# Count banks in one layout, evacuated in pairs, and another split of the nodes between dense and gathered work

## The edit

Every count bank now has the layout "source, then node", whatever the grain, so matmuls of grain 1 or 2 write PSUM with a stride of four elements, and ScalarE copies two banks with one instruction, in runs of four elements on both sides. TensorE waits for free banks in pairs. 68 half-blocks are counted, not 56; from the 24th on a body counts four of them. The dense nodes become 2560, 2560 and 4352, so the first gathered tiles become 683, 683 and 907, and the number of bodies goes from 47, 42 and 46 to 44, 44 and 41 (the last turn of layer 2 holds one body). A layer 0 unit fills five PSUM banks, not four, and has three buffers in every turn; its tail is 18 bodies, not 16. Working buffers of the step preparation are laid out more closely; that part of the diff and the odd last body in the engines' loops are cut here.

```diff
@@ -41,10 +41,10 @@
...
 QUAD = 4
-HBS = 56
+HBS = 68
 PAIR = 2 * HB
-DENSE = (32 * HB, 44 * HB, HBS * HB)
-FIRST = (623, 723, 827)
+DENSE = (40 * HB, 40 * HB, HBS * HB)
+FIRST = (683, 683, 907)
 BODIES = [-(-(TILES - f) // n) for f, n in zip(FIRST, PER_BODY)]
...
@@ -81,17 +81,17 @@
...
 STEP_PAD = NCH * P
-assert all(sum(caps_of(hb)) % SLOTS == 0 for hb in range(HBS)) and STEP_PAD <= STEPS
+assert all(sum(caps_of(hb)) % SLOTS == 0 for hb in range(HBS)) and STEP_PAD <= 16 * P
 TABLE_BODIES = 2
-COUNT_LOOPS = ((8, 24), (24, HBS))
-FIRST_TAIL = TABLE_BODIES + 2 + 3 + sum((b - a) // 2 for a, b in COUNT_LOOPS)
+COUNT_LOOPS = ((8, 24, 2), (24, HBS, 4))
+FIRST_TAIL = TABLE_BODIES + 2 + 3 + sum((b - a) // n for a, b, n in COUNT_LOOPS)
 TAIL = BODIES[0] - FIRST_TAIL
-FULL_TURNS = 2
-FIRST_BUFFERS = PARTS
+FIRST_BUFFERS = PARTS - 1
+UNIT_TURNS = UNITS // FIRST_BUFFERS
 FIRST_UNIT_WORDS = DENSE[0] + 4 * IN_C
-assert HBS % 4 == 0 and all((b - a) % 4 == 0 for a, b in COUNT_LOOPS) and 2 * TAIL == W
+assert HBS % 4 == 0 and all((b - a) % 4 == 0 for a, b, _ in COUNT_LOOPS) and UNITS % FIRST_BUFFERS == 1 and 2 * UNIT_TURNS == W and TAIL > UNIT_TURNS
...
@@ -102,7 +102,7 @@
...
 OWN_TURN = CHUNKS // len(OWN_AT)
-assert all(b % 2 == 0 and b // 2 > END_TURN for b in BODIES[1:]) and OWN_TURN > PASS_TURN and OWN_TURN < END_TURN
+assert all(b // 2 > END_TURN for b in BODIES[1:]) and OWN_TURN > PASS_TURN and OWN_TURN < END_TURN
 assert (LAST_UNITS - 1) % TURN_UNITS < TURN_UNITS - 1 and CHUNKS % len(OWN_AT) == 1
...
@@ -261,12 +262,14 @@
...
+        rest2 = [ring[:, PER_BODY[2] + b, :] for b in range(max(PER_BODY) - PER_BODY[2])] + [late_rest[:, :]]
+        assert len(rest2) == TURN_UNITS and HID == 2 * OUT_C
         units_of = [[unit_parts(words, DENSE[0], IN_C) for words in first_buffers]]
...
             nodes = HB * PASS_HBS[layer]
-            words = nodes + 4 * width
+            words = nodes + (4 if layer == 1 else 2) * width
             assert TURN_UNITS * words <= PADDED
-            units_of.append([unit_parts(area[:, b * words:(b + 1) * words], nodes, width) for b in range(TURN_UNITS)])
+            units_of.append([unit_parts(area[:, b * words:(b + 1) * words], nodes, width, None if layer == 1 else rest2[b]) for b in range(TURN_UNITS)])
...
@@ -405,11 +408,9 @@
...
-            if isinstance(turn, int) and turn < FULL_TURNS:
-                return turn * PARTS + g
             if g == PARTS - 1:
                 return None
-            unit = turn * (PARTS - 1) + (FULL_TURNS + g)
+            unit = turn * FIRST_BUFFERS + g
             return None if isinstance(turn, int) and unit >= UNITS else unit
...
@@ -491,21 +492,26 @@
...
                 at += 1
-            for a, b in COUNT_LOOPS:
+            for a, b, n in COUNT_LOOPS:
                 steps = 4 * sum(caps_of(a))
                 with eng.Fori(0, (b - a) // 4) as t:
-                    for half in range(2):
-                        body(t * 2 + (at + half), two(a, t * steps + (STEP_BASE[a] + half * steps // 2), t * 2 + (a // 2 + half), half))
-                at += (b - a) // 2
+                    if n == 2:
+                        for half in range(2):
+                            body(t * 2 + (at + half), two(a, t * steps + (STEP_BASE[a] + half * steps // 2), t * 2 + (a // 2 + half), half))
+                    else:
+                        caps = quad_caps(a)
+                        body(t + at, lambda g: counting(range(QUADS_HB), t * steps + (STEP_BASE[a] + g * steps // 4), t * 4 + (a + g),
+                                                        g // 2, caps, grain_of(a), g % 2))
+                at += (b - a) // n
             assert at == FIRST_TAIL
...
                 return lambda g: tail(g, turn)
-            for turn in range(FULL_TURNS + 1):
+            body(at, tail_of(0))
+            with eng.Fori(1, UNIT_TURNS) as turn:
                 body(turn + at, tail_of(turn))
-            with eng.Fori(FULL_TURNS + 1, TAIL - 1) as turn:
+            for turn in range(UNIT_TURNS, TAIL):
                 body(turn + at, tail_of(turn))
-            body(BODIES[0] - 1, tail_of(TAIL - 1))
...
@@ -538,8 +544,11 @@
...
             loop(OWN_TURN + 1, END_TURN, 1, own=False)
-            for t in range(END_TURN, BODIES[layer] // 2):
+            for t in range(END_TURN, -(-BODIES[layer] // 2)):
                 alone(t)
+
+        def parts_in(layer, t):
+            return PARTS if isinstance(t, int) and t * 2 + 1 == BODIES[layer] else TURN_PARTS
...
@@ -562,8 +571,8 @@
         def dense_ps(layer, f, b):
-            return ps[:, (4 + b, 2 + f * 3 + b, 3 + b)[layer], :]
-        assert DENSE[0] <= 4 * 512 and PASS_HBS[1] <= 3 * 8 and PASS_HBS[2] <= 5 * 8
+            return ps[:, (3 + b, 2 + f * 3 + b, 3 + b)[layer], :]
+        assert DENSE[0] <= 5 * 512 and PASS_HBS[1] <= 3 * 8 and PASS_HBS[2] <= 5 * 8
...
@@ -632,16 +641,15 @@
...
-                            sp.wait_ge(s_unit_used, unit - (PARTS - 1 if isinstance(turn, int) and turn <= FULL_TURNS else PARTS - 2))
+                            sp.wait_ge(s_unit_used, unit + (1 - FIRST_BUFFERS))
                         load_unit(0, g, unit, 0, tb0)
...
                 sp.wait_ge(s_count_out[half], 16 * HBS // 4)
-            for turn in range(FULL_TURNS + 1):
+            load_first(0)
+            with sp.Fori(1, UNIT_TURNS) as turn:
                 load_first(turn)
-            with sp.Fori(FULL_TURNS + 1, TAIL - 1) as turn:
-                load_first(turn)
-            load_first(TAIL - 1)
+            load_first(UNIT_TURNS)
             sp.wait_ge(s_unit_used, UNITS)
...
@@ -930,16 +938,16 @@
             def keep_counts(quads, step, hb, half, caps, grain, odd):
-                for k in quads:
-                    step = step + sum(caps[k])
+                for k in quads[::2]:
+                    step = step + sum(caps[k]) + sum(caps[k + 1])
                     if k == 0 and odd == 0 and not (isinstance(hb, int) and hb < 4):
...
                     column = odd * HB + k * QUAD
-                    nc.scalar.activation(count_half[:, half, :, column:column + QUAD].rearrange("p s (q n) -> p q s n", n=grain),
-                                         ps[:, 4 + k % 4, 0:CODES].rearrange("p (q s n) -> p q s n", q=QUAD // grain, n=grain),
-                                         ACT.Copy).then_inc(s_count_ev, 1)
+                    nc.scalar.activation(count_half[:, half, :, column:column + 2 * QUAD].rearrange("p s (b n) -> p b s n", b=2),
+                                         ps[:, 4 + k % 4:6 + k % 4, 0:CODES].rearrange("p b (s n) -> p b s n", n=QUAD),
+                                         ACT.Copy).then_inc(s_count_ev, 2)
...
@@ -1069,14 +1077,15 @@
...
                 for k in quads:
-                    if not (isinstance(hb, int) and hb == 0 and k < 4):
-
-                        pe.wait_ge(s_count_ev, hb * QUADS_HB + (k - 3))
+                    if (k % 2 == 0 or k == quads[0]) and not (isinstance(hb, int) and hb == 0 and k < 4):
+
+                        pe.wait_ge(s_count_ev, hb * QUADS_HB + (k // 2 * 2 - 2))
                     for q, cap in enumerate(caps[k]):
...
                                 pe.wait_ge(s_count_hot, step + min(n, slot - first + LANES - slot % LANES))
-                            nc.tensor.matmul(ps[:, 4 + k % 4, q * w:(q + 1) * w], low_hot[:, slot % SLOTS, :], code_hot[:, slot % SLOTS, 0:w],
+                            nc.tensor.matmul(ps[:, 4 + k % 4, 0:CODES].rearrange("p (s n) -> p s n", n=QUAD)[:, :, q * grain:(q + 1) * grain],
+                                             low_hot[:, slot % SLOTS, :], code_hot[:, slot % SLOTS, 0:w].rearrange("p (s n) -> p s n", n=grain),
                                              start=(c == 0), stop=(c == cap - 1)).then_inc(s_count_step, 1)
...
@@ -1118,7 +1127,7 @@
...
                     dense_unit(0, at, unit, of, isinstance(unit, int) and unit == 0, isinstance(unit, int) and unit == UNITS - 1)
-                if g % 2 == 1:
+                if g % 2 == 1 and not (isinstance(turn, int) and turn >= UNIT_TURNS):
...
@@ -1582,7 +1591,7 @@
...
                     split_unit(0, g, unit, turn)
-                if g % 2 == 0:
+                if g % 2 == 0 and not (isinstance(turn, int) and turn >= UNIT_TURNS):
                     window_degrees(turn * 2 + g // 2, g // 2)
...
@@ -1731,7 +1740,7 @@
                 def turn(t, units, chunks, coming):
-                    for q in range(TURN_PARTS):
+                    for q in range(parts_in(layer, t)):
                         i, g, at = part_of(t, q)
```

More of the change, by code:

```diff
@@ L184, in gnn_kernel @@
         outside = sb("outside", [P, 1], i32)
+        late_rest = sb("late_rest", [P, 2 * OUT_C])
         late_hot = onehot[:, 0:P // W, :].rearrange("p a w -> p (a w)")
@@ L202, in gnn_kernel @@
         src_nat, dst_nat = slots[0].bitcast(i32), slots[1].bitcast(i32)
-        src_f, inside = slots[2], slots[3]
```

(29 more changed lines are left out.)

## The computation

```python
def _sage_conv(x, src, dst, Wl, bl, Wr):
    agg = jax.ops.segment_sum(x[src], dst, num_segments=x.shape[0])
    deg = jax.ops.segment_sum(jnp.ones_like(dst, dtype=x.dtype), dst, num_segments=x.shape[0])
    mean = agg / jnp.maximum(deg, 1.0)[:, None]
    return mean @ Wl + bl + x @ Wr
...
def _L0_gnn_ref(x, edge_index, Wl0, bl0, Wr0, g0, b0, Wl1, bl1, Wr1, g1, b1, Wl2, bl2, Wr2):
    src, dst = (edge_index[0], edge_index[1])
    h = _sage_conv(x, src, dst, Wl0, bl0, Wr0)
    h = jax.nn.relu(_batchnorm(h, g0, b0))
    h = _sage_conv(h, src, dst, Wl1, bl1, Wr1)
    h = jax.nn.relu(_batchnorm(h, g1, b1))
    return _sage_conv(h, src, dst, Wl2, bl2, Wr2)
h = jnp.maximum(_layernorm(x, axis=-1), 0.0)
x = x + _L0_gnn_ref(h, edge_index, ...)
```

## Where the time went without the edit

| What | Value |
|---|---|
| measured time, median (range) | 4087.78 us (4081.13 to 4095.67) |
| profiled execution, and its span | 4081.6 us, 4079.7 us |
| TensorE busy (matmul) | 3239.2 us, 79% |
| GpSimd busy | 2774.2 us, 68% |
| VectorE busy | 1840.2 us, 45% |
| ScalarE busy | 789.5 us, 19% |
| indirect gathers | 2516, 1025 ns each |
| dense matmuls (L1106) | 1372.6 us and 176.4 us busy |
| count matmuls (L1079) | 1616, 325.7 us busy |
| copies of count banks (L940) | 896, 491.2 us busy |
| TensorE on the chain that ended last | 51% of the span |
| GpSimd on that chain | 14% |
| mean granted TensorE clock | 0.805 of full speed |

### One profiled run, no edit

One profiled execution on the slowest core, in us unless ns is written; L12 is line 12 of the kernel. 1 busy time (PEld: TensorE's weight loads), 2 busy tenths in 40 slices (PEclk: granted clock), 3 DMA queues, 4 the chain that ended last, 5 costly groups with the idle time before them and its releaser, 6 DMA issues.

```text
span 4079.7 us, 64888 instructions
## 1 busy us (share of the span) xinstructions
PE 3239.2 (79%) x18088; PEld 2207.2 (54%) x18088; DVE 1840.2 (45%) x5320; ACT 789.5 (19%) x1811; POOL 2774.2 (68%) x2744
## 2 busy tenths in 40 slices
PE   2364656656688887989999999999897989898845
PEld 2253544333355555866666666666685555555533
DVE  6574665444488875533333333333273333333323
ACT  1269554444400001410000000000012000000002
POOL 5474777777777771157666767777654777777777
PEclk7555665655588888989999999999698999988865
DMA  5422544344476664386656666665549777777633
GB/s 129 133 63 76 184 159 172 139 169 141 169 212 174 169 179 162 128 265 186 180 172 184 185 179 182 183 186 170 172 141 300 214 207 215 215 213 198 177 115 91
DMA packets 721465, 702.54 MB, mean 172 GB/s; under 512 B 58727, under 2 KB 640249, under 8 KB 716618
## 3 DMA queue, kind: packets, MB, share of 16 engines
q1 hardware_dynamic: 621176, 476.91, 38.7%
q0 software_dynamic: 95200, 222.66, 19.1%
q10 hardware_dynamic: 4978, 1.59, 0.2%
HBM read 546.76 MB, written 154.17 MB: 172 GB/s over the span
## 4 chain that ended last, share of the span: by engine, by line
PE 51%; POOL 14%; issue 12%; DVE 8%; DMA 7%; ACT 4%; DVEq 2%; SPq 1%; ACTq 0%; POOLq 0%
PE ps L1106 27%; PE ps L1063 15%; POOL ring L815 13%; DMA ring<-table,idx_now 5%; ACT big L940 4%; DVE big L1466 2%; PE ps L1255 2%; PE ps L1240 2%; DVE area L1494 1%; DVE wrong L1491 1%; PE ps L1189 1%; DVEq L1469 1%; DMA table<-area 1%; PE ps L1196 1%; PE ps L1079 1%
## 5 line engine op out<-in xcount | busy, mean ns | idle before, releaser
L815 POOL DMA_INDIRECT ring<-table,idx_now x2516 | 2578.1, 1025 | 961.0 <-issue 726.9
L1063 PE MATMUL ps<-onehot,ring 128*128 128x32 f32 x6712 | 987.3, 305 | 534.2 <-DMA ring<-table,idx_now 352.6
L1106 PE MATMUL ps<-area 128*128 128x512 f16 (+1 forms) x6264 | 1372.6, 381 | 0.8 <-ACT big L990 0.8
L1466 DVE TENSOR_TENSOR big<-big,ps 128x32 f32 (+1 forms) x2516 | 502.0, 200 | 1853.9 <-PE ps L1063 1443.6
L1063 PEld LDWEIGHTS ps<-onehot,ring 128*128 128x128 f32 x6712 | 968.9, 227 | 610.5 <-issue 560.8
L1106 PEld LDWEIGHTS ps<-area 128*128 128x128 bf16 x6264 | 650.4, 106 | 661.1 <-issue 137.0
L926 ACT ACTIVATE idx_now<-idx_all 128x5 int32 (+3 forms) x540 | 116.1, 217 | 2836.2 <-PE ps L1063 2804.0
L940 ACT ACTIVATE big<-ps 128x392 f16<-128x392 f32 x896 | 491.2, 715 | 21.1 <-PE ps L1079 19.4
L1079 PE MATMUL ps<-area 128*128 128x196 f16 (+2 forms) x1616 | 325.7, 364 | 102.2 <-ACT big L940 74.3
L1565 DVE TENSOR_TENSOR area<-iota_code,area 128x1024 f16<-128x1024 f16 (+4 forms) x406 | 338.4, 886 | 64.3 <-PE ps L1079 63.6
L1079 PEld LDWEIGHTS ps<-area 128*128 128x128 f16 x1616 | 167.4, 131 | 237.3 <-ACT big L940 179.9
(11 more groups left out here) (145 smaller groups left out, 1524.0 us busy)
## 6 DMA issues: line engine op xcount, KB each, us to landing
edge_count<-big SPq DMA_DIRECT2D x28, 3136.0 KB, 10.1
area<-edge_count SPq DMA_DIRECT2D x98, 896.0 KB
area<-edge_count SPq DMA_DIRECT2D x98, 704.0 KB
ring<-table,idx_now POOLq DMA_INDIRECT x2516
big<-edge_count SPq DMA_DIRECT2D x33, 1024.0 KB
area<-table SPq DMA_DIRECT2D x98, 256.0 KB
ring<-input SPq DMA_DIRECT2D x98, 256.0 KB, 2.6
input<-ring SPq DMA_DIRECT2D x48, 512.0 KB, 3.8
```

The source lines that it names most:

```text
L815: pool.indirect_dma_start(out=ring[:, g * n + j, 0:width], out_offset=None, in_=table[layer][:, :], in_offset=bass.IndirectOffsetOnAxis(ap ...
L1063: last = nc.tensor.matmul(to[:, m * W:(m + 1) * W], ring[:, k, m * P:(m + 1) * P], onehot[:, k, :], start=True, stop=True)
L1106: last = nc.tensor.matmul(dense_ps(layer, f, b_)[:, 0:wide].rearrange("p (h c) -> p h c", c=PAIR), plane[:, of:of + P], counts[:, at // PA ...
L1466: V.tensor_tensor(sums, sums, step, ALU.add).then_inc(s_acc[layer], 1)
```

## A guess before measuring

GpSimd's gathers were taken to pace the kernel except layer 1, which was TensorE's, and an early stretch with ScalarE 95% busy. Layers 0, 1 and 2 gave -63, -14 and -60, about -137 us: 3950 us, range 3880 to 4025.

## On the chip

Change in run time: -3.6%.

The kernel takes 3940.11 us (3936.95 to 3944.9) where the one before takes 4085.09 us on the same chips: a ratio of 0.9642, with an interval of 0.9621 to 0.9664. That is 145 us less.

What follows compares the result with a forecast made beforehand.

Steps and rivals of the forecast that it cites:

- Copies (predicted -40 us): Layer 0's early counting: the stretch with ScalarE 95% busy, 93 gathers in 180 us, becomes GpSimd's at 1.46 us, about -40 us.
- Three bodies less in layer 0 (predicted -84 us): Layer 0: three bodies of 20 gathers less, about -84 us.
- slower gathers beside the counting (predicted +25): Layer 0: 12 more blocks of counting slow GpSimd, 1172 ns a gather beside counting against 944 alone, about +25 us.
- Layer 0's dense tail (predicted +26 us): Layer 0's dense bodies: 18 more matmuls of 512 columns, 3.9 us, make a body 29.5 us instead of 28, +26.
- Layer 2 (predicted -60 us): Layer 2 in sum: five gather bodies less, -100 us, and longer turns from added TensorE columns, +40 us.
- the removed bodies: Layer 2: five gather bodies less at 20 us each, -100 us.
- The +40 for wider dense units: Layer 2: 4.9 us more columns on TensorE's 35.3 of 40.1 us a turn, so about 42, +40 over 20 turns.
- Layer 1 (predicted -14 us, measured +45): Layer 1 in sum: narrower dense units save 64 us of TensorE, two more bodies at the gather pace cost 50 us.
- The two added bodies: Layer 1: two more bodies go through at the gather pace after the dense work, 25 us a body, +50 us.
- The 64 us of TensorE columns: Layer 1: 98 units lose 12 x 128 columns each, -64 us of TensorE, which was 1089 of 1090 us busy.
- More counted steps: Layer 0's sum: more steps to prepare, +10 us.

## Afterwards

### Why the prediction was right in its sum, and wrong in four of its terms

**The main cause.** The kernel is 145 us faster because layers 0 and 2, which run at GpSimd's pace, gather 140 tiles fewer (layer 1 gathers 40 more), and because two early bodies stopped waiting for ScalarE. The largest piece is layer 2: five bodies of 16 gathers less, 923.4 to 822.9 us. With layer 2 alone put back to 3584 dense nodes the kernel took 4042.44 us in one run, 102 us more. Next is layer 0, 81 us less between its first and last gather. The new layout and the copies in pairs, alone in the kernel before, brought it to 4033.75 us from 4088.17, so some 54 us of the 145 are theirs. Layer 1's part works against this: with layer 1 alone put back the kernel took 3904.42 us, 36 us less than with the whole change. Layer 0's split and its counting were never put back alone. The three experiments add up to -120 us, and the 25 us that are left are layer 0's and those of the step to layer 1 by difference only.

**Copies (predicted -40 us): right.** The stretch with ScalarE 95% busy was read as the only one that ScalarE paces. A copy of one bank with single f16 elements as its runs took 2127 ns, one every 1.74 us; the copy of two banks in runs of four takes 822 ns. The two bodies shrank by 48 us, from 48.8 and 55.8 us to 28.0 and 28.5. No later count body gained.

**Three bodies less in layer 0 (predicted -84 us) and slower gathers beside the counting (predicted +25): the mechanism right, the second term half of what it is.** Against the 28 us of a body elsewhere in the layer, sixteen count bodies of 29.3 us were 21 us over, and eleven of 34.5 us are 72 us over: +51, not +25. The count body's length is GpSimd's, which from 660 to 1010 us waited for another engine for 1.2 us in all: VectorE's comparison of 128x3136 elements (the wide one) holds a gather that starts while it runs. The trace of the kernel after shows it in one place (start, duration, what; the first row is two comparisons, one of 128x1024 and then a wide one):

```profile
812.33 2.39 DVE L1574 TENSOR_TENSOR area<-iota_code,area 128x1024 f16<-128x1024 f16 x2 [1.33 <-PE ps L1087]
...
813.10 2.44 POOL L823 DMA_INDIRECT ring<-table,idx_now  x1 [0.30 <-issue]
...
815.84 0.94 POOL L823 DMA_INDIRECT ring<-table,idx_now  x1 [0.30 <-issue]
```

The comparisons end at 814.72 us and the gather ends 0.82 us later, at 815.54; its neighbour, which met none, takes 0.94 us. Over 660 to 1010 us the 99 gathers that overlap no wide comparison take 0.95 us in the mean, and the 76 that start during one take 2.16 us. With 44 of the 88 wide comparisons left out of those stretches a count body fell to 28.8 us and the kernel to 3894.01 us; that settles it against TensorE, the copies and the stores. The Trainium skill, page "SBUF — State Buffer", section "Who interferes with whom", says that a VectorE instruction with two SBUF inputs contends with a GpSimd instruction that reads SBUF, and calls the port pair that they share an exclusive lock; the trace agrees, with 2.44 us beside 0.94. Which part of the gather is held isn't shown.

**Layer 0's dense tail (predicted +26 us): wrong.** A dense unit got a fifth bank, and a body was expected to go from 28 to 29.5 us, because TensorE was 24.9 us busy of 28 (sixteen bodies at 1.5 us are 24, not 26). It takes 28.0 to 28.1 us in both kernels. The step that failed is the charge for a nearly full engine that isn't the one that paces: of the 3.9 us of columns a body about half went into TensorE's idle time, which fell from 11% to 4% of the stretch, and the rest is matched by a granted clock of 0.94, not 0.88. What did cost time is the change from counting to the tail: two bodies there take 35.0 and 30.2 us, 9 us over 28. One body of 33 to 44 us stands there in every kernel that counts 68 half-blocks, and none in the two that count 56; no run isolates why.

**Layer 2 (predicted -60 us): the removed bodies right, the charge on the rest wrong.** Five bodies at 20.1 us gave the -100. The +40 for wider dense units (TensorE from 35.3 to 40.2 us busy in a turn of 40.1 us, so 42 us a turn) didn't come: the turn is 40.2 us before and after, with TensorE at 95% and the DMA engines at 0.90. The step that failed is the sum of busy time at the old clock: with the columns added the clock was 0.97 and not 0.91, and 4.9 us of columns raised TensorE's busy time by 2.7 us only.

**Layer 1 (predicted -14 us, measured +45): wrong, in the sign too.** The two added bodies cost what was expected: the last five bodies of the layer take 25 us each. The 64 us of TensorE columns were expected back, since TensorE had no idle time. Most weren't: a body with dense work takes 27.7 us in both kernels. The step that failed is turning removed columns into time at the old clock. The granted clock fell from 0.95 to 0.89 over the 1032 us, which is 62 us of full speed. What TensorE did before it fell is the same mixture, dense units and gathered tiles of 32 columns, with the units narrower. Whether the narrower units make it fall was tested by giving the units the 128 columns back as useless repeats: the clock went to 0.94 and the kernel to 3951.2 us, 11 us more for 64 us of columns. The layer's dense stretch, 1082.5 to 1085.8 us in three traces with the narrow units, was 1101.0 us with the repeats, and with the old units 1089.5 us in the kernel before and 1104.2 us when they alone were put back into the kernel after. So the narrower units save between 4 and 22 us over the layer, not 64, and the old units alone vary by 15 us between two kernels. The Trainium skill, page "TensorE: Matmul & The Clock Gate", section "Why this matters for your kernels", names padding of thin matmuls as one of two ways to keep the clock from oscillating; here padding the third matmul of each plane from 256 to 384 columns did raise the clock, from 0.89 to 0.94, but the time rose by 11 us, so as a way to gain time the runs don't bear it out. What exactly within the mixture makes the clock fall isn't shown.

**Preparation and the step between the layers.** More counted steps were given +10 us, and the first gather starts 12.9 us later. Not foreseen were 17 us between layers 0 and 1. Before, the three reloads of the layer's input are issued at 1568 us, directly ahead of the store of the inverse degrees, which then issues at 1577 us; after, the tail has two turns that need no full set of units, the reloads go out at 1470 us under the last gathers, and the store follows the degrees at once at 1499.7 us. SyncE's timeline shows this for the kernel before:

```profile
1568.33 8.85 SPq L682 DMA_DIRECT2D big<-input  x3
1577.22 6.37 SPq L685 DMA_DIRECT2D inverse_dram<-degrees  x1
```

And for the kernel after:

```profile
1470.56 9.66 SPq L690 DMA_DIRECT2D big<-input  x3
1499.67 0.41 SPq L693 DMA_DIRECT2D inverse_dram<-degrees  x1
```

This reading rests on the traces alone; no run isolates it. The step takes 205 to 208 us in every kernel with the new tail, and 225 to 229 us in the two with the old one.

The predicted total, 3950 us, lies 10 us from the measured one by luck, because the errors cancel. Layer 1 came out 59 us above its term and the preparation 3 us above; layer 2 came out 40 us below, the step between layers 0 and 1 17 us below, and layer 0's gathers 8 us below. Within layer 0 the count bodies (26 us above) and the start of the tail (9 above) nearly cancel the rest of the tail (26 below) and the copies (8 below).

### What to carry to other kernels

Find what paces each stretch, and charge a change to that engine alone: columns added to a TensorE that was 88% busy but didn't pace left the length of a body as it was here, twice. Where TensorE itself paces, don't turn removed columns into time at the old clock: read the granted clock again after the change, for here it moved between 0.89 and 0.94 with 128 columns in every third matmul. Moving work from a gather to a dense unit pays where GpSimd paces (20 us a body in layer 2), and the reverse doesn't pay where TensorE does.

### What the runs showed of the hardware

- Of 64 us of columns added to a TensorE without idle time, 15 to 18 us showed in its stretch: the granted clock was 0.89 with dense units that take 6.65 us at the fast clock, and 0.94 with units of 7.29 us, with the same gathers and loads. The same stretch of the same units took 1089.5 us in one kernel and 1104.2 us in another.
- A gather issued by GpSimd takes 0.94 to 0.95 us, with the DMA engines at a share of 0.90 as well; one that starts while VectorE runs the 128x3136 f16 comparison of two SBUF operands ends 0.82 us after the comparison does: 64 of 65 such gathers before the change, 88 of 90 after it.
- ScalarE's copy from PSUM to f16 took 2127 ns for 392 elements that land one by one, 527 ns for 392 that land in runs of four, and 822 ns for 784 that land in runs of four.
- Counting matmuls of 98 columns (grain 1) that write single elements of PSUM with a stride of four run at about half the rate. At 1.2 GHz they start 162 ns apart in the median, against 81 ns when written densely, and take 436 ns, against 279 ns; at 2.4 GHz they start 84 ns apart. Those of 196 columns, which write pairs of neighbours (grain 2), start 162 ns apart at 1.2 GHz and 84 ns at 2.4 GHz in either layout. The mean of 324 ns after the change mixes both clocks. None of it showed in a body, where GpSimd paces.
